# Value projection on all four 64x64 array regions, in two banks with four quarter evictions

**Profiler page.** The page is one execution under the profiler, slowest core; times in us unless marked ns, Lnnn a source line. Parts: engine busy times, 40 slices in busy tenths (PEclk is TensorE's granted clock), DMA queues, the critical chain, the costliest instruction groups (busy, mean ns, idle before and its releaser), DMA issues.

```text
span 1397.5 us, 38410 instructions; the slowest of 8 cores (1390.1 to 1397.5 us)
## 1 busy us (share of the span) xinstructions
PE 1148.9 (82%) x16908; PEld 562.0 (40%) x16954; DVE 1000.3 (72%) x1447; ACT 786.3 (56%) x1218; POOL 270.4 (19%) x135
## 2 busy tenths in 40 slices
PE   1567898989898989898989898989899998657873
PEld 1234353535353535353444444443535353313321
DVE  5235777877787868686868786878777777585843
ACT  0233656565656565666656575656565656336564
POOL 0201313122131313131313131313131310100000
PEclk9989998989899999999989998999989899777996
DMA  3001010101001000100010101010101000178896
GB/s 84 1 3 34 2 33 2 59 2 50 15 32 33 33 32 33 32 33 32 30 36 3 62 3 62 3 62 2 63 3 62 2 33 2 41 169 192 263 268 158
DMA packets 47753, 72.06 MB, mean 52 GB/s; under 512 B 8924, under 2 KB 43364, under 8 KB 43620
## 3 DMA queue, kind: packets, MB, share of 16 engines
q1 hardware_dynamic: 43900, 52.67, 14.2%
q10 hardware_dynamic: 3688, 16.93, 3.0%
HBM read 34.84 MB, written 33.62 MB: 49 GB/s over the span
## 4 chain that ended last, share of the span: by engine, by line
PE 35%; DVE 32%; ACT 9%; POOL 7%; issue 5%; SPq 4%; DMA 2%; another core or an unknown queue 2%; ACTq 1%; DVEq 0%; POOLq 0%
POOL rstd L401 7%; PE ps L608 7%; DVE rows_in L1107 7%; PE ps L679 6%; DVE f L1107 6%; DVE mx L1089 6%; SPq L362 4%; PE ps L587 3%; PE ps L623 3%; ACT rows_in L932 3%; PE ps L546 2%; PE ps L574 2%; PE ps L476 2%; PE ps L552 2%
## 5 line engine op out<-in xcount | busy, mean ns | idle before, releaser
L401 POOL TENSOR_TENSOR rstd<-var,half_neg 128x32 f32<-128x32 f32 x32 | 202.2, 6318 | 912.7 <-DVE var L1068 912.7
L1089 DVE TENSOR_REDUCE mx<-ps 128x8 bf16<-128x512 f32 x256 | 164.1, 682 | 84.9 <-PE ps L552 84.9
L932 ACT ACTIVATE rows_in<-ps,hidden 128x512 f32<-128x512 f32 x256 | 156.5, 692 | 112.8 <-PE ps L679 112.7
L883 ACT ACTIVATE rows_in<-ps 128x512 f32<-128x512 f32 x256 | 132.2, 602 | 136.0 <-PE ps L587 135.8
L822 ACT ACTIVATE rows_in<-ps,vecs,qmask 128x512 f32<-128x512 f32 x128 | 99.6, 778 | 129.7 <-PE ps L518 128.9
L1107 DVE SCALAR_TENSOR_TENSOR f<-x,channels,f 128x1024 f32<-128x1024 f32 x128 | 163.0, 1280 | 11.8 <-ACT f L906 4.8
L1107 DVE SCALAR_TENSOR_TENSOR rows_in<-rows_in,channels 128x1024 f32<-128x1024 f32 x128 | 163.9, 1281 | 8.0 <-DVE rows_in L1107 0.5
L679 PE MATMUL ps<-z,w 64*128 64x512 f32 x512 | 152.7, 721 | 6.1 <-DVE z L1158 6.1
L546 PE MATMUL ps<-bias_g,ident_bf 128*128 128x512 bf16 x256 | 100.5, 420 | 62.5 <-DVE mx L1089 50.6
L608 PE MATMUL ps<-rows_in,v 128*64 128x64 f32 x4096 | 133.5, 223 | 8.3 <-DVE z L1207 6.2
L608 PEld LDWEIGHTS ps<-rows_in,v 128*64 128x64 f32 x4096 | 125.1, 138 | 35.1 <-issue 28.2
(11 more groups left out here) (193 smaller groups left out, 1516.0 us busy)
## 6 DMA issues: line engine op xcount, KB each, us to landing
rows_out<-in_x SPq DMA_DIRECT2D x16, 1024.0 KB, 5.3
out<-rows_out SPq DMA_DIRECT2D x56, 192.0 KB
rows_in<-y_scratch SPq DMA_DIRECT2D x10, 1024.0 KB, 9.7
y_scratch<-f ACTq DMA_DIRECT2D x8, 1024.0 KB, 4.2
y_scratch<-rows_in ACTq DMA_DIRECT2D x7, 1024.0 KB, 4.2
rows_in<-y_scratch SPq DMA_DIRECT2D x3, 896.0 KB, 16.0
rows_in<-y_scratch SPq DMA_DIRECT2D x3, 768.0 KB, 17.0
max_rows<-mx_t SPq DMA_DIRECT2D x128, 4.0 KB, 1.7
```

The costliest lines, as they stand in the source:

```text
L401: return tt(rstd[:], var[:], half_neg[:], ALU.pow).then_inc(S[signal], 1)
L883: actf(prob[:, o % 2, b, :], ps[:, s_bank + b, :], ACT.Exp).then_inc(S["exp_done"], 1)
L932: actf(hid[:, k % 2, j, :], ps[:, f_banks[j], :], ACT.Gelu, bias=b_1[:, j // 2:j // 2 + 1]).then_inc(S["gelu_done"], 1)
L1089: V.tensor_reduce(mx[:].rearrange("p (a c) -> p a c", c=32)[:, 2 * (j % 2):2 * (j % 2) + 2, c0:c0 + 4], ps[:, g_bank + n % 2, :].rearrange ...
```

**Starting point.**

| what | us |
| --- | --- |
| PE busy | 1148.9 (82%) |
| DVE busy | 1000.3 (72%) |
| ACT busy | 786.3 (56%) |
| POOL busy | 270.4 (19%) |
| value projection on PE, 2048 matmuls (L531) | 80.0 |
| value evictions on ACT, 128 of 64x512 (L832), 590 ns each | 75.5 |
| one guard pass at full clock on the chain (L546 0.54, L552 0.39) | 0.93 |
| the power for the second norm on POOL (L401), one | 6.42 |
| tile to tile, by the same row of the chain (690.30 to 762.43) | 72.13 |

**Computes.**

```
xn = _layernorm(x_hw, norm1_g, norm1_b)
win = windows of 8x8 pixels of xn: (-1, 64, C)
qkv = win @ qkv_w + qkv_b                      # q, k, v
attn = softmax(q @ k.T * scale + bias)
out = (attn @ v) @ proj_w + proj_b
x_hw = x_hw + out
xn = _layernorm(x_hw, norm2_g, norm2_b)
ffn = gelu(xn @ ffn_w1 + ffn_b1) @ ffn_w2 + ffn_w2_b
x_hw = x_hw + ffn + depthwise3x3(x_hw) + dw_b  # then layer 1
```

**Modification.**

`project_v` splits each chunk of 8 windows in two halves of 4. The first half's result goes to the image half's own partitions in one bank, the second half's to the other image half's partitions in a second bank, as `project_qk` already does. `take_v` takes four pieces of 64x256 instead of two of 64x512. All chunks now use the same two banks, `proj_bank` and `stat_bank`. Chunk 0 therefore waits for the last residual (`x1_ready`) and comes after `project(3)`; chunk 1 comes after `guard(g, 0, 0)`; both are evicted ahead of the squares of the second norm. The statistics of the second norm wait for chunk 1's eviction.

```diff
-        v_banks = (stat_bank, stat_bank, stat_bank, proj_bank)
+        v_banks = (proj_bank, stat_bank)
...
             def project_v(g, k):
                 if k:
                     pe.wait_ge(S["v_ready"], 4 * g + k)
-                if g and k == 3:
-                    pe.wait_ge(S["var_ready"], second_norm(g - 1))
-                for w8 in range(8):
-                    for s, h in halves():
-                        last = mm(ps[h, v_banks[k], 64 * w8:64 * w8 + 64], z1[h, 8 * k + w8, :], w_v[h, :],
-                                  start=True, stop=True)
+                if g:
+                    pe.wait_ge(S["x1_ready"], 4 * g)
+                    if k > 1:
+                        pe.wait_ge(S["var_ready"], second_norm(g - 1))
+                for w4 in range(4):
+                    for cross in range(2):
+                        for s, h in halves():
+                            last = mm(ps[(upper, lower)[s ^ cross], v_banks[cross], 64 * w4:64 * w4 + 64],
+                                      z1[h, 8 * k + 4 * cross + w4, :], w_v[h, :], start=True, stop=True)
                 last.then_inc(S["v_mm"], 1)
...
                 project(2)
                 if more:
                     project_qk(T + 1, 0)
-                    project_v(T + 1, 0)
                     project_qk(T + 1, 1)
                 project(3)
                 if more:
+                    project_v(T + 1, 0)
+                    guard(T + 1, 0, 0)
                     project_v(T + 1, 1)
-                    guard(T + 1, 0, 0)
...
                 if more:
                     guard(g, 1, 0)
+                if more:
+                    pe.wait_ge(S["v_ready"], 4 * g + 2)
                 norm_stats(second_norm(T), proj_bank)
...
             def take_v(g, k):
                 act.wait_ge(S["v_mm"], 4 * g + k + 1)
-                for s, h in halves():
-                    last = actf(v[h, 8 * k:8 * k + 8, :, s, 0:HD].rearrange("p w j d -> p (w j) d"),
-                                ps[h, v_banks[k], :].rearrange("p (w d) -> p w d", d=HD), ACT.Copy)
+                for cross in range(2):
+                    for s, h in halves():
+                        w0 = 8 * k + 4 * cross
+                        last = actf(v[h, w0:w0 + 4, :, s, 0:HD].rearrange("p w j d -> p (w j) d"),
+                                    ps[(upper, lower)[s ^ cross], v_banks[cross], 0:HALF_BANK].rearrange(
+                                        "p (w d) -> p w d", d=HD), ACT.Copy)
                 last.then_inc(S["v_ready"], 1)
...
                 if more:
                     take_qk(g, 0)
+                    take_qk(g, 1)
                     take_v(g, 0)
-                    take_qk(g, 1)
+                    take_v(g, 1)
                 for c in range(NCH):
                     square("mean2", T, c)
                 if more:
-                    take_v(g, 1)
                     for k in (2, 3):
                         take_qk(g, k)
                         take_v(g, k)
```

**Effect.** The edit cost 1.3% of the run time.

The changed kernel took 1417.0 us (median of 4 runs, three of them 1415.5 to 1417.2), against 1399.05 us for the kernel before. The ratio is 1.0126, 95% interval 1.0106 to 1.0145: 1.3% slower, some 18 us. The forecast was 1405.5 us.

The account below looks back on a forecast made before the run. No engine is full; each tile is one serial chain of 72 us. A loss of about 0.45 us per tile, 6.8 us over 15 tiles, led to a forecast of 1405.5 us, range 1396.5 to 1414.

Parts of the forecast that it names:

- The direction: Whole kernel: slower, with chance 0.60, against 0.18 for the same time and 0.22 for faster.
- one loss, in the order of the work: Last residual to the second norm's transpose: the new serial order loses about 0.45 us per tile, 6.8 us over 15 tiles.
- The serial sum: Last residual to the second norm's transpose: wait, chunks, evictions, centrings, guard pass, squares and statistics take 8.2 us, against 7.5.
- the last residual 0.28 us earlier: End of the last residual: at 707.0 instead of 707.28, its projection no longer queuing behind the late query-key matmuls.
- a value chunk on four regions: Chunks 0 and 1 in the serial path: 512 columns in each region, sized at 0.57 us each.
- four evictions with their waits: Chunk 0's evictions, ahead of chunk 1 in the serial path: 1.5 us with waits.
- the two centrings: Centring for the second norm, before and after the guard pass: 1.09 us each.
- the wait behind the residual: Between the last residual and value chunk 0: 0.14 us.
- the squares and the statistics: End of the serial path, before the transpose: the last two squares 1.15 us, statistics 1.15 us.
- case of a faster kernel: Row maxima start 0.35 us sooner and set the variance; 15 times 0.3 us saved, ending at 1394.3 us; faster 0.22.
- The step that failed: Value chunks 2 and 3, beside POOL's power: no gain; less PE work might bring the half clock sooner, no size given.

**Why the prediction was wrong.**

The direction was right, and the size was not: 1405.5 us was forecast, 1417.0 measured, outside the range. The forecast saw one loss, in the order of the work, and there are two of nearly the same size.

**The main cause.** The slowest core lost 18 us and the mean of the 8 cores ("the mean core", in one profiled execution of each kernel) 15.8. Some half of it is the order: the first value chunk now waits for the last residual, its four evictions (1.55 us) stand between it and the second chunk, and the centring for the second norm comes behind both. From the last residual to the transpose that opens that norm's variance a tile took 7.50 us before and 8.33 after; the rest of the new order gives 0.28 back. With only two of the first chunk's four evictions in the changed kernel it took 7.49 us, and the kernel 1399.1 us, the time of before. The other half is TensorE's clock: with only the two late value chunks (2 and 3, which run beside the second norm's power of 6.42 us on GpSimd) on four regions, and everything else as before, that stretch stayed at 7.50 us, yet the time at half clock in 14 tiles rose from 116 to 158 us, as with the whole change, and the mean core lost 7.1 us. The rest of the change alone lost 7.9 us in the profiled execution, and 7.9 to 9.6 in the three runs in which no core's granted clock fell below 0.907. The halves are not independent: without those two evictions the half clock was also shorter, 139 us, for a reason that stays open.

**The serial sum came out right, in part because its errors cancelled.** It put the new path at 8.2 us for 7.5, and the last residual 0.28 us earlier. Measured in the 92 of 96 tiles whose clock stays full there: 8.26 for 7.50, and 0.28 earlier (35.49 for 35.77). That is a net 0.48 us a tile against 0.45 forecast. Inside it, in the tile looked at, some terms were too small: a value chunk on four regions takes 0.69 to 0.74 us, not 0.57, so half the columns don't halve the time of 1.15, and four evictions with their waits took 1.59, not 1.5. Others were too large: the two centrings took 0.86 and 1.02 us of the chain, not 1.09 each, and the wait behind the residual 0.04, not 0.14. The sum also ended in the squares and the statistics; these were over 0.08 us ahead of the row maxima, which ended last and which the forecast kept for its case of a faster kernel. The total of 8.2 us is right, but that the terms added up to it is in part luck.

**The step that failed: "Value chunks 2 and 3 run beside POOL's power and gain nothing. Less work for PE there might also bring the half clock sooner."** The first put these chunks' share at nothing; the second named the mechanism and gave it no price. It came to 0.44 us a tile on the mean, some 6.6 us in 15 tiles. Over the tiles the fall to half clock came 1.3 us sooner against the power and the return 1.2 us later, so guard passes (the matmuls ahead of the row maxima, 0.93 us at full clock, 1.70 at half) and the first feed-forward chunk ran at half clock for longer. All of these lie on the chain. When the late chunks' matmuls were issued twice in the changed kernel, the half clock went back from 158 to 116 us and the stretch behind the power from 7.28 to 6.80 us. The Trainium skill, page "TensorE: Matmul & The Clock Gate", section "What's actually happening", says the clock is set by how busy PE has been of late, with half rate as its resting state. The doubled chunks agree: the granted clock was back to 0.94 behind a stretch of 2.99 us busy in 3, where the changed kernel, busy for 2.46 us there, stayed at 0.50.

**What was left out.** Fifteen times 0.48 and fifteen times 0.44 are 13.8 of the mean core's 15.8 us. Some 0.8 of the rest are four tiles in which the clock fell a second time (below). What is left sits mostly at the start: the first tile took 1.2 us more, 1.04 of it between its last residual and the transpose (7.22 us before, 8.26 after), with no earlier residual to set against it, and the step from the first tile to the second took 1.7 us more, where later steps took 1.0. The first tile's part comes with the order and not with the late chunks: 35.4 us before, it took 35.3 with only the late chunks changed and 36.9 with everything else changed. The step grew with either (0.6 and 1.0 us). How it divides further was not tried.

**A cost of the new wait beside its length.** TensorE now stands idle twice, before the first value chunk (for the last residual) and behind it (for its evictions). In 4 tiles of 96 the clock fell there, and each such tile took 1.5 us more. With the late chunks as before it was 13 tiles, with their matmuls doubled 19, and the slowest cores of these two kernels took as long as with the whole change (1417.3 us both) though the mean core was 7.9 and 3.5 us faster than it in the profiled executions (1401.3 and 1405.7 for 1409.2). Why some tiles have it and others not was not settled. In 33 of these 36 tiles (4, 13 and 19) the half clock of the tile before had ended 17.9 to 18.3 us behind the start of its power, but other tiles with the same place don't have it.

**What to carry to other kernels.**

Work taken from TensorE beside a long wait can cost time: here it also held the clock up for the critical matmuls behind the wait, and 7.1 us of the mean core went with it. Before such work is shortened, read the granted clock over the stretch and price the matmuls that follow at half clock. And sharing banks between chunks turns an eviction that nobody waited for into a link of the chain. Its place alone did not cost: with two of the first value chunk's four evictions there (0.75 us) the row maxima hid them, at 7.49 us from the last residual to the transpose, and four (1.51 us) made it 8.26. So ask how much of a new link the path beside it can hide.

**What the runs showed of the hardware.**

- Two parts of a change came near to adding up in the mean core (7.1 and 7.9 us for 15.8, in one execution each) but not in the slowest one: 1406 and 1413 us for the parts and 1415 for the whole in the profiled executions, where the kernel before had 1399. With the late chunks as before, the cores of one execution lay between 1394.0 and 1411.6 us, and the slowest sets the time.
- A matmul stream of 32 with 64 columns took 1.15 us on two 64x64 regions and 0.69 to 0.74 on four; at the rate of the query-key matmuls (896 columns in each of four regions in 1.03 us) its 512 columns in each region would have taken an estimated 0.59.
- The clock doesn't answer smoothly to the work. Tiles of one kernel, the one before, took 70.0 us with 3.4 us at half clock, 72.0 with 6.8, 72.0 with 10.2 and 72.6 with 13.7 (means of 9, 36, 43 and 8 tiles); the changed kernel's tiles went up to 74.6 us, where the clock fell twice.
